# First layer of a two-layer recurrent and attention model: eight dense experts replaced by routed expert tiles, with the step order merged from four streams

## The chip, the cores and the metric

The kernel runs on one core of one Trainium2 chip. The metric is the device time of one execution in microseconds. The engines are TensorE (PE in the profile; its weight loads are PEld), VectorE (DVE), ScalarE (ACT), GpSimd (POOL) and SyncE (SP), which only issues transfers here. Each engine runs its own instructions in the order in which they stand, and semaphores tie the engines together.

## The reference

Sixteen rows (batch entries) of 512 tokens with 128 channels go through two layers. Each layer normalises its input, computes a sequence branch `s` and a gate branch `g`, and adds their product:

```python
x = L0_attn_x
xn = _layernorm(x, axis=-1)
s = _L0_attn_ref(xn, ...)                 # time-mix recurrence (WKV scan)
g = _silu(_L0_ffn_ref(xn, ...))           # attention + FFN, plus a mixture of 8 experts, top 2
x = x + s * g
xn = _layernorm(x, axis=-1)
s = _L1_attn_ref(xn, ...)                 # causal attention, 8 heads
g = _silu(_L1_ffn_ref(xn, ...))           # mixture of 16 experts, top 2, with a capacity
x = x + s * g
return x
```

In the first layer the gate branch is causal attention with 16 heads of 8 dimensions, an FFN of 512 hidden units, and the expert mixture, in which the reference computes every expert for every token and picks two:

```python
probs = jax.nn.softmax(xt @ router_w, axis=-1)
topw, topi = jax.lax.top_k(probs, K)
g = jax.nn.silu(jnp.einsum('td,edh->eth', xt, ew1)) * jnp.einsum('td,edh->eth', xt, ew3)
eo = jnp.einsum('eth,ehd->ted', g, ew2)
sel = jnp.take_along_axis(eo, topi[:, :, None], axis=1)
moe_out = jnp.sum(topw[:, :, None] * sel, axis=1).reshape(b, s, d)
return rmsnorm(moe_out, moe_norm_w)
```

## The kernel before

`build_layer` makes the first layer, `second_layer` the second, one after the other. In `build_layer` the work goes row by row, in a loop over rows: while row r+1 is in its front stage (transposes, router, queries and keys, the eight dense experts, maxima of the scores), row r is in its back stage (exponentials, values, time mix, FFN, output). `plan_of` writes the step list of a stage and `merged` interleaves front and back by the paces in `PACE`. Each engine walks that one list and does its share of each step, so the list sets the order on every engine. Results in PSUM go through six banks, three for each stage, and one each for the expert sum and the values.

Every expert is computed for all 512 tokens of a row (`expert_unit`, `expert_down`: gate, up, down, L547 and L608), and its hidden units are multiplied by the token's weight, zero for experts that were not picked. Scores are taken twice: `max_unit` (L623, masks L626) makes them to find the row maximum, which DVE reduces (L1121), and `scores` (L647, masks L673) makes them again with the maximum subtracted, for ACT's exponential (L866). There are 22 maximum units and 20 exponential units a row, each with two halves of eight heads; queries are held in two stacks in which the other half's partitions are zero, so that each product contracts over all 128 rows. `values` (L687) puts four heads in four column groups of 32. The time mix runs on POOL (`shifted_mix`, L930 to L932), PE, DVE (scans at L1175, L1190 and L1191, reciprocal at L1208) and ACT.

The second layer works differently: it first normalises all sixteen rows, picks two experts for every token, scatters the tokens by indirect transfers to slots sorted by expert (128 issues on POOL, L1848), and runs the experts on quads of four 128-token tiles (`gate_up` L1723, `down` L1732) beside the attention of rows 6 to 12; in rows 13 to 15 it gathers each token's two results (128 issues on POOL, L1880) and forms the output. `second_plan` merges its streams by `side_by_side` and the costs in `COST`.

## Time and profile before

| | us |
|---|---|
| median of three runs (lowest, highest) | 3005.28 (3002.48, 3013.81) |
| profiled execution, its own time | 2995.46 |
| its span | 2993.8 |
| PE busy in the span | 2155.8 (72%) |
| DVE busy | 1702.6 (57%) |
| ACT busy | 1137.9 (38%) |
| POOL busy | 633.6 (21%) |

The busy times are sums over two layers with different limits, so they are read by stage: the first layer ends at about 2183 us. A PE time is the time that the profile models for an instruction, from start to end; matmuls overlap, so what one costs a stream is read from start to start. An f32 product is shown as two instructions. PEclk is the granted TensorE clock as a share of full speed.

### The profile page before, as it was taken

What the parts mean: (1) busy time and instruction counts of PE and PEld (TensorE: products, weight loads), DVE (VectorE), ACT (ScalarE), POOL (GpSimd) and SP (SyncE); (2) the same over time, 40 slices, a digit from 0 to 9 for tenths busy, and PEclk for the clock granted to TensorE, in tenths of its full rate; (3) what the DMA queues carried; (4) which work ended last, traced back from release to release, by engine and by line L of the source; (5) the groups of instructions that cost most, each with busy time, mean ns of one, the idle gap of its engine ahead of it and who ended that gap; (6) DMA issues with size and microseconds to landing.
All of it is one profiled execution on the core that took longest, in us unless ns stands there. A gap on an engine that the chain in (4) does not pass through costs nothing. (4 is left out here: it accounts for less than half of the span.)

```text
span 2993.8 us, 39345 instructions
## 1 busy us (share of the span) xinstructions
PE 2155.8 (72%) x12572; PEld 1146.7 (38%) x12572; DVE 1702.6 (57%) x3407; ACT 1137.9 (38%) x2338; POOL 633.6 (21%) x787
## 2 busy tenths in 40 slices
PE   4778786777778677787867777787645875999653
PEld 1334343333333333343433333333333443767431
DVE  4655665565665556566655656655358652554463
ACT  1234151433415243341514334151433553555443
POOL 1101010110101011010101101010020675444576
PEclk9688898888978888897988888887767997999886
DMA  3010010101001010100101010010030224555443
GB/s 91 5 37 28 25 45 26 36 18 36 28 25 41 30 36 18 36 28 25 45 26 36 18 36 28 25 37 15 16 91 9 68 74 124 172 169 163 117 111 91
DMA packets 117861, 155.95 MB, mean 52 GB/s; under 512 B 14540, under 2 KB 96892, under 8 KB 114396
## 3 DMA queue, kind: packets, MB, share of 16 engines
q1 hardware_dynamic: 70768, 73.42, 7.9%
q0 software_dynamic: 23168, 63.99, 7.5%
q10 hardware_dynamic: 23772, 16.88, 1.8%
q8 instruction: 50, 0.82, 0.1%
q14 instruction: 103, 0.84, 0.1%
HBM read 100.56 MB, written 53.67 MB: 52 GB/s over the span
## 5 line engine op out<-in xcount | busy, mean ns | idle before, releaser
L1121 DVE TENSOR_REDUCE row_max<-front 128x1 f32<-128x512 f32 (+3 forms) x704 | 418.9, 637 | 238.0 <-PE front L626 236.7
L623 PE MATMUL front<-k_stack,q_stack 128*128 128x128 bf16 (+3 forms) x1024 | 265.7, 375 | 314.9 <-DVE row_max L1121 180.1
L866 ACT ACTIVATE probs<-back 128x512 f32<-128x512 f32 x640 | 347.4, 595 | 153.0 <-PE back L673 152.4
L647 PE MATMUL back<-q_stack,k_stack 128*128 128x512 bf16 (+3 forms) x1024 | 221.1, 334 | 120.2 <-ACT probs L866 90.1
L1947 DVE TENSOR_REDUCE row_max_second<-front_second 128x1 f32<-128x512 f32 (+3 forms) x352 | 204.4, 634 | 76.3 <-PE front_second L1632 74.8
L623 PEld LDWEIGHTS front<-k_stack,q_stack 128*128 128x128 bf16 x1024 | 73.8, 101 | 440.3 <-issue 289.2
L915 POOL TENSOR_SCALAR root_of<-ssum 128x4 f32<-128x4 f32 x48 | 11.2, 234 | 1051.1 <-ACT sq L846 1051.1
L1773 ACT ACTIVATE probs_second<-back_second 128x512 f32<-128x512 f32 x320 | 173.3, 593 | 128.7 <-PE back_second L1677 128.6
L823 ACT ACTIVATE hidden_f<-back 128x512 f32<-128x512 f32 x64 | 38.2, 597 | 408.7 <-PE back L547 408.7
L915 POOL TENSOR_SCALAR root_of<-meanvar 128x4 f32<-128x4 f32 x16 | 3.2, 198 | 885.0 <-DVE meanvar L1004 885.0
L647 PEld LDWEIGHTS back<-q_stack,k_stack 128*128 128x128 bf16 x1024 | 88.2, 104 | 251.1 <-issue 139.3
L1652 PE MATMUL back_second<-q_second,k_second 128*128 128x384 bf16 (+3 forms) x512 | 104.7, 321 | 76.0 <-ACT probs_second L1773 47.7
L687 PE MATMUL values_bank<-probs,v 128*32 128x512 f32 (+3 forms) x2048 | 152.7, 439 | 0.0
L1848 POOL DMA_INDIRECT expert_in<-normed_second,slot_id_second x128 | 123.4, 964 | 116.7 <-DVE expert_id_second L2038 75.1
L608 PE MATMUL experts_sum<-hidden_e,we_down 128*128 128x512 f32 x256 | 143.7, 644 | 1.3 <-DVE hidden_e L1111 1.3
L547 PE MATMUL back<-hT,w 128*128 128x512 f32 x256 | 142.9, 688 | 0.7 <-ACT hT L775 0.7
L626 PE MATMUL front<-future_key,identb 128*128 128x128 bf16 (+2 forms) x704 | 139.8, 291 | 0.0
L1629 PE MATMUL front_second<-k_second,q_second 112*128 112x128 bf16 (+3 forms) x512 | 105.5, 315 | 47.5 <-DVE row_max_second L1947 29.6
L547 PE MATMUL front<-xnT,we_gate 128*128 128x512 f32 x256 | 137.4, 619 | 0.0
L1880 POOL DMA_INDIRECT late_second<-expert_out,slot_id_second x128 | 126.6, 989 | 45.9 <-issue 40.1
L547 PE MATMUL front<-xnT,we_up 128*128 128x512 f32 x256 | 132.6, 600 | 3.4 <-DVE split_rest L1027 3.4
L775 ACT ACTIVATE hT<-back 128x512 f32<-128x512 f32 x16 | 9.6, 597 | 328.5 <-PE back L529 328.5
(289 smaller groups left out, 4162.2 us busy)
## 6 DMA issues: line engine op xcount, KB each, us to landing
normed_second<-in_moe_w POOLq DMA_DIRECT2D x144, 192.0 KB, 3.1
qk_scratch<-parts SPq DMA_DIRECT2D x32, 384.0 KB, 3.1
expert_in<-zeros ACTq DMA_DIRECT2D x16, 640.0 KB, 5.1
normed_second<-expert_in POOLq DMA_DIRECT2D x36, 256.0 KB, 3.7
expert_out<-late_second POOLq DMA_DIRECT2D x36, 256.0 KB, 2.8
q_stack<-qk_scratch SPq DMA_DIRECT2D x32, 192.0 KB
k_stack<-qk_scratch SPq DMA_DIRECT2D x32, 192.0 KB
x_in<-in_x SPq DMA_DIRECT2D x16, 256.0 KB, 18.3
```

Of the source, the lines that this page charges most:

```text
L547: pe.matmul(slot.tile[0:rows, :], w, src, start=True, stop=True).then_inc(slot.full, 1)
L608: pe.matmul(SUM.tile[:], we_down[:, e, :], hidden_e[:, e % 2, :], start=(e == 0), stop=last)\
L623: pe.matmul(banks[half][:, c, 0:(i + 1) * P], Q[half][:, j0 + c, i * P:(i + 1) * P], K[:, j0 + c, 0:(i + 1) * P], start=(c == 0), stop=False)
L626: pe.matmul(banks[half][:, :, i * P:(i + 1) * P], identb[:], future_key[:].unsqueeze(1).to_broadcast([P, count, P]), start=False, stop=True)\
L647: pe.matmul(dst, K[:, j, kb * P:(kb + 1) * P], Q[half][:, j, kb * P:T], start=first, stop=False)
L687: mm = pe.matmul(OUT.tile[32 * c:32 * c + 32, kb * P:T], V[:, kb, 4 * g + c, :], src, start=(kb == 0), stop=(kb == 2), skip_group_check=True)
L866: act.activation(probs[:, g % 2, 2 * u + half, :], slot.tile[:], ACT.Exp).then_inc(slot.taken, 1)
L1121: dve.tensor_reduce(row_max[:, i, h0:h0 + heads], src[:, :, 0:(i + 1) * P], AX.X, ALU.max)\
L1773: act.activation(probs[:, g % 2, 2 * u + half, :], back[use].tile[:], ACT.Exp).then_inc(back[use].taken, 1)
L1848: pool.indirect_dma_start(out=xe_dram, out_offset=bass.IndirectOffsetOnAxis(slot_id[:, k, n:n + 1], 0), in_=xn[:, n, :], in_offset=None).t ...
L1880: pool.indirect_dma_start(out=y[:, r % 2, k, i * C:(i + 1) * C], out_offset=None, in_=eo_dram, in_offset=bass.IndirectOffsetOnAxis(slot_id ...
L1947: dve.tensor_reduce(row_max[:, i, h0:h0 + heads], src[:, :, 0:(i + 1) * P], AX.X, ALU.max)\
```

## The change

The first layer is written anew in the manner of the second (`first_layer` with `first_plan`); the second layer stays as it is.

* All rows are normalised first, the router's logits of all rows are kept, and during row 0 DVE picks two experts for every token. POOL then scatters the tokens to slots by 128 indirect transfers. 34 quads of four tiles of 128 tokens (`QUADS`) run beside rows 3 to 12; SP loads each tile and the weights of its expert, whose number it reads from SBUF. In rows 13 to 15, and after them, each row's results are gathered, weighted, normalised and put together with its stored FFN sum and branch (`combine`); there is one buffer for these, so a gather waits for the row before it to be finished.
* `first_plan` merges four streams for every row r by costs (`FIRST_COST`): attention of row r; front of row r+2 and maxima of row r+1; time mix of row r with the FFN of row r-1; and routing, experts or combination. ("rest",) is a step that does nothing and only spaces the others. `drained_in_time` then moves a step forward where more than four front banks would be held.
* Scores: queries and keys of the two halves of the heads lie at partitions 0 to 63 and 64 to 127, and each product contracts over its own half (48 rows, or 51 with the maximum). Masks are added by two products of 64 rows, one for each half of the diagonal block (`row_of`).
* The time mix is written with a relative exponent, its numerator and the residual sums lie on POOL; expert and FFN gates use tanh with two DVE products in place of Silu with one.
* Stacks, maxima and probabilities have their own buffers for two rows; seven units of probabilities are held in a ring.

```diff
-def merged(pace, front, back):
...
-def plan_of(layer, heads, experts, ffn_units):
...
-def build_layer(nc, a, layer, x_src, x_dst, unused_slots, unused_results, cleared):
...
-                def max_unit(n):
...
-                            pe.matmul(banks[half][:, c, 0:(i + 1) * P], Q[half][:, j0 + c, i * P:(i + 1) * P],
-                                      K[:, j0 + c, 0:(i + 1) * P], start=(c == 0), stop=False)
...
-                        pe.matmul(banks[half][:, :, i * P:(i + 1) * P], identb[:],
-                                  future_key[:].unsqueeze(1).to_broadcast([P, count, P]), start=False, stop=True)\
-                            .then_inc(slot[half].full, 1)
...
+def first_plan(rows, heads, quads, ffn_units):
...
+    def attention(r):
+        out = []
+        for g in range(groups * r, groups * r + groups):
+            last_group = g >= 2 and (g - 2) % groups == groups - 1
+            out.append(("exp", g, 0))
+            out += [("turn", g - 2)] if g >= 2 else []
+            out.append(("exp", g, 1))
+            out += [("values", g - 1)] if g else []
+            out += [("v", r)] if g % groups == 0 else []
+            out.append(("exp", g, 2))
+            out += [("attnT", (g - 2) // groups)] if last_group else []
+            out += [("exp", g, 3), ("exp", g, 4)]
+        return out
...
+    def time_mix(r):
+        if r >= rows:
+            return []
+        return [("mix", r, 0), ("mix", r, 1), rest, rest, ("rkvr", r, 0), ("mix", r, 2), ("state1", r), ("rkvr", r, 1), ("state2", r),
+                ("rkvr", r, 2), ("state3", r), rest, rest, ("state4", r), rest, rest, rest, ("state5", r), rest, ("s", r)]
...
+    def combine(r0, r1):
+        out = []
+        for r in range(r0, r1):
+            out += [("gather", r), rest, rest, rest, ("combine1", r), ("combine2", r), rest, rest, ("combine3", r), rest, ("combine4", r)]
+        return out
+    def merge(*streams):
+        return side_by_side(*streams, cost=FIRST_COST)
...
+    quads_in, combined_in = range(3, 13), {13: (0, 4), 14: (4, 8), 15: (8, 13)}
+    for r in range(rows):
+        extra = routing if r == 0 else []
+        if r in quads_in:
+            n = r - quads_in[0]
+            extra = experts(quads * n // len(quads_in), quads * (n + 1) // len(quads_in))
+        elif r in combined_in:
+            extra = combine(*combined_in[r])
+        first = [("stacks", r + 1)] if r + 1 < rows else []
+        first += [*front(r + 2), *maxima(r + 1), *([rest] * 10)]
+        if r + 3 < rows:
+            first.append(("xr", r + 3))
+        order += merge(attention(r), first, time_mix(r) + tail(r - 1), extra)
+        if r == 0:
+            order += [("scatter", n) for n in range(rows)]
+    last, left = groups * rows - 1, 13
+    order += [("turn", last - 1), ("values", last), *combine(left, left + 1), ("turn", last), ("attnT", rows - 1)]
+    order += merge(tail(rows - 1), combine(left + 1, rows - 1)) + combine(rows - 1, rows)
+    return order
...
+def first_layer(nc, a, x_src, x_dst, xe_dram, eo_dram, unused_slots, unused_results, cleared):
+    B, T, C = x_src.shape
+    NB = T // P
+    N = B * NB
+    H, D, DV = 16, 8, 8
+    J, G = H // 2, H // 4
+    E = a["moe_w0"].shape[0]
+    FF = a["w1"].shape[1]
+    NF = FF // P
+    QUADS = (2 * B * T + E * (P - 1)) // P // 4 + 1
...
+                for c in range(heads):
+                    for half in range(2):
+                        rows = slice(64 * half, 64 * half + COPIES * D)
+                        pe.matmul(dst[half][:, c, 0:(i + 1) * P], q[rows, j0 + c, i * P:(i + 1) * P],
+                                  k[rows, j0 + c, 0:(i + 1) * P], start=(c == 0), stop=False)
+                for sub in range(2):
+                    for half in range(2):
+                        rows, key = slice(64 * half, 64 * half + 64), 64 * sub
+                        mm = pe.matmul(dst[half][:, :, i * P + key:(i + 1) * P], row_of[rows, sub, :],
+                                       future_key[rows, sub, key:P].unsqueeze(1).to_broadcast([64, heads, P - key]),
+                                       start=False, stop=(sub == 1))
+                        if sub:
+                            mm.then_inc(bank[half].full, 1)
...
+                for n in range(NB * r, NB * r + NB):
+                    for k in range(2):
+                        pool.indirect_dma_start(out=xe_dram, out_offset=bass.IndirectOffsetOnAxis(slot_id[:, k, n:n + 1], 0),
+                                                in_=xn[:, n, :], in_offset=None).then_inc(scattered, 16)
...
+            def gather(r):
+                if r == 0:
+                    for n in range(2):
+                        pool.wait_ge(ye_stored[n], 16 * ((QUADS + 1 - n) // 2))
+                else:
+                    pool.wait_ge(out_ready, r)
+                for i in range(NB):
+                    for k in range(2):
+                        pool.indirect_dma_start(out=y[:, k, i * C:(i + 1) * C], out_offset=None, in_=eo_dram,
+                                                in_offset=bass.IndirectOffsetOnAxis(slot_id[:, k, NB * r + i:NB * r + i + 1], 0))\
+                            .then_inc(gathered, 16)
```

POOL in the first layer, first rows of the batch. Before, what stands there after a row's last mix are the roots of two norms, and then the next row's mix:

```order
L930 TENSOR_SCALAR mix_a<-xnT,omix 128x512
L931 TENSOR_SCALAR mix_b<-xnT,cols 128x512
L932 TENSOR_TENSOR mix<-mix_b,mix_a 128x512
L915 TENSOR_SCALAR root_of<-meanvar 128x4
L916 TENSOR_TENSOR rstd<-root_of,minus_half 128x4
L915 TENSOR_SCALAR root_of<-ssum 128x4
L916 TENSOR_TENSOR rms<-root_of,minus_half 128x4
```

The changed kernel, from the end of row 0's time mix to the first mix of row 1 (`expert_in` holds the sorted tokens):

```order
L915 TENSOR_TENSOR k_rel_first<-expo_first,v_mix_first 128x512
L917 TENSOR_TENSOR v_mix_first<-expo_first,v_mix_first 128x512
L924 TENSOR_TENSOR rwkvT_first<-expo_first,p_all_first 128x512
L925 TENSOR_TENSOR rwkvT_first<-rwkvT_first,v_mix_first 128x512
L895 DMA expert_in<-normed_first,slot_id_first 17408x128 x128
L907 TENSOR_SCALAR mix_part_first<-xnT_first,omix_first 128x512
L908 TENSOR_SCALAR mix_first<-xnT_first,cols_first 128x512
L909 TENSOR_TENSOR mix_first<-mix_first,mix_part_first 128x512
```

The 128 scatter issues now stand between the time mix of row 0 and that of row 1.

PE in the first layer. Before, in the loop: a score unit of 256 columns, gate and up of an expert, and the values of a group:

```order
L673 MATMUL back_0<-past_query,identb 128x2x128 x2
L547 MATMUL front_0<-xnT,we_gate 128x512 [waits front0_taken_0]
L547 MATMUL front_0<-xnT,we_up 128x512 [waits front1_taken_0]
L687 MATMUL values_bank<-probs,v 32x512 [waits values_bank_taken_0]
L687 MATMUL values_bank<-probs,v 32x512 x3
L687 MATMUL values_bank<-probs,v 32x384 x4
L687 MATMUL values_bank<-probs,v 32x128 x4
L687 MATMUL values_bank<-probs,v 32x256 x4
```

The changed kernel, at the beginning of row 1 (`rk_first` multiplies the first mix of row 1; `back` are exponential units, `front` all else):

```order
L505 MATMUL back_first<-ident_first,attnU_first 128x128 [waits back1_taken_first,out0_taken_first]
L505 MATMUL back_first<-ident_first,attnU_first 128x128 x3
L511 MATMUL front_first<-mix_first,rk_first 128x512 [waits front3_taken_first,mix_ready_first]
L587 MATMUL back_first<-q_first,k_first 128x384 [waits back2_taken_first,back0_taken_first]
L587 MATMUL back_first<-q_first,k_first 128x384
L587 MATMUL back_first<-q_first,k_first 128x128 x2
L615 MATMUL back_first<-past_query_first,row_of_first 128x2x64 x2
L615 MATMUL back_first<-past_query_first,row_of_first 128x2x128 x2
L511 MATMUL front_first<-xnT_first,wq_first 128x512 [waits front0_taken_first,front1_taken_first]
L511 MATMUL front_first<-xnT_first,wk_first 128x512 [waits front2_taken_first]
L641 MATMUL out_first<-probs_first,v_first 32x512 [waits out0_taken_first,back0_taken_first]
```

Ahead of these rows, row 1 has one score unit and one group of transposes. PE then comes to the product with `rk` and waits there for `mix_ready`; behind it stand the row's score units. Products of half the array (L587, L615), of the whole array (L511) and of 32 columns (L641) alternate.

POOL in row 13 of the changed kernel, where the results are gathered (`late` holds them); before, the first layer has no such step:

```order
L929 TENSOR_SCALAR root_row_first<-ssum_first 128x4
L930 TENSOR_TENSOR rms_first<-root_row_first,minus_half_first 128x4
L915 TENSOR_TENSOR k_rel_first<-expo_first,v_mix_first 128x512
L917 TENSOR_TENSOR v_mix_first<-expo_first,v_mix_first 128x512
L953 DMA late_first<-expert_out,slot_id_first 128x128 x8
L924 TENSOR_TENSOR rwkvT_first<-expo_first,p_all_first 128x512
L925 TENSOR_TENSOR rwkvT_first<-rwkvT_first,v_mix_first 128x512
```

A group of eight gathers now stands between the steps of the row's time mix, behind the root of the norm of the sum before it (L929, L930).

## Rows read from the trace of the kernel before

**Rows 1.** Busy time by stage: window, us, busy us of each engine, PEclk, DMA, GB/s.

```profile
150.00:2100.00 1950.00, 1462.49 (x7489) 700.79 (x7488) 1161.89 (x2274) 702.79 (x1483) 197.91 (x242) 0.85 0.09 31
...
2183.00:2329.00 146.00, 79.61 (x440) 52.66 (x441) 107.29 (x268) 55.67 (x118) 28.47 (x39) 0.68 0.21 52
...
2345.00:2457.00 112.00, 91.11 (x803) 54.55 (x802) 61.51 (x124) 60.50 (x111) 85.18 (x89) 0.98 0.25 75
...
2574.00:2748.00 174.00, 157.09 (x1379) 119.75 (x1379) 90.98 (x168) 94.44 (x173) 73.68 (x120) 0.99 0.57 167
...
1120.00:1132.00 12.00, 8.34 (x30) 3.31 (x28) 7.80 (x13) 0.60 (x1) 0.00 (x0) 0.50 0.00 0
```

**Rows 2.** One line of the program, DVE's output sum: duration ns, first and last start.

```profile
L1240 DVE SCALAR_TENSOR_TENSOR x_out<-gate,back x16: 686/687/689, 252.0 to 2181.1; 128x512 f32<-128x512 f32 x16
```

**Rows 3.** Timeline, maxima of the first layer: start us, us, engine, instruction, idle before.

```profile
1122.03 1.29 DVE L1121 TENSOR_REDUCE row_max<-front 128x1 f32<-128x512 f32 x2 [0.64 <-PE front L626]
...
1122.86 1.01 PE L623 MATMUL front<-k_stack,q_stack 128*128 128x512 bf16 x2 [0.77 <-DVE row_max L1121]
...
1124.02 1.29 DVE L1121 TENSOR_REDUCE row_max<-front 128x1 f32<-128x512 f32 x2 [0.71 <-PE front L626]
```

**Rows 4.** Groups by line and shape, 1000 to 2000 us: count, busy us, mean ns.

```profile
L866 ACT ACTIVATE probs<-back 128x512 f32<-128x512 f32 x308 | 167.2, 595 | 72.2 <-PE back L673 71.9
...
L1121 DVE TENSOR_REDUCE row_max<-front 128x1 f32<-128x512 f32 x118 | 76.0, 686 | 69.5 <-PE front L626 69.5
...
L1121 DVE TENSOR_REDUCE row_max<-front 128x1 f32<-128x384 f32 x128 | 65.3, 551 | 16.0 <-PE front L626 15.1
...
L1208 DVE RECIPROCAL t<-expo 128x512 f32<-128x512 f32 x7 | 23.5, 3352 | 0.2
...
L1190 DVE TENSOR_TENSOR_SCAN q_all<-expo 128x512 f32<-128x512 f32 x8 | 9.8, 1226 | 0.3
...
L1137 DVE SCALAR_TENSOR_TENSOR tok_a<-back,rms,norms 128x128 f32<-128x128 f32 x60 | 16.9, 344 | 35.4 <-POOL rms L916 35.4
```

**Rows 5.** Timeline, first layer: a sum on POOL beside one on DVE.

```profile
1062.39 2.08 POOL L932 TENSOR_TENSOR mix<-mix_b,mix_a 128x512 f32<-128x512 f32 x1
...
1063.45 1.57 DVE L1176 SCALAR_TENSOR_TENSOR expo<-o_all,decay 128x512 f32<-128x512 f32 x1
```

**Rows 6.** Timeline of PE, second layer: masks before and after the values step.

```profile
2362.88 0.28 PE L1632 MATMUL front_second<-future_key_second,identb_second 128*128 128x128 bf16 x2
2363.08 2.36 PE L1697 MATMUL out_second<-probs_second,v_second 128*32 128x512 f32 x32
2365.37 0.50 PE L1629 MATMUL front_second<-k_second,q_second 112*128 112x384 bf16 x2
...
2366.15 0.28 PE L1632 MATMUL front_second<-future_key_second,identb_second 128*128 128x128 bf16 x2
2366.27 1.11 PE L1588 MATMUL back_second<-wv_second,turned_second 128*128 128x128 f32 x8
```

**Rows 7.** Timeline of PE, first layer: f32 products of 512 columns, two instructions each.

```profile
1035.96 1.02 PE L547 MATMUL front<-mix,rv 128*128 128x512 f32 x2
1036.82 1.02 PE L547 MATMUL front<-mix,rr 128*128 128x512 f32 x2
```

**Rows 8.** Timeline of POOL, second layer: first and last of 128 scatter issues.

```profile
2329.10 1.24 POOL L1848 DMA_INDIRECT expert_in<-normed_second,slot_id_second  x1 [75.15 <-DVE expert_id_second L2038]
...
2493.09 0.95 POOL L1848 DMA_INDIRECT expert_in<-normed_second,slot_id_second  x1 [0.30 <-issue]
```

**Rows 9.** Timeline, last output row: first of eight gathers, weighing, tanh, last sum.

```profile
2974.17 0.94 POOL L1880 DMA_INDIRECT late_second<-expert_out,slot_id_second  x1 [0.30 <-issue]
...
2985.67 1.28 ACT L1807 ACTIVATE late_second<-late_second,weight_second 128x128 f32<-128x128 f32 x4 [6.65 <-DMA late_second<-expert_out,slot_id_second]
...
2988.16 0.63 ACT L1812 ACTIVATE late_second<-late_second 128x512 f32<-128x512 f32 x1 [1.21 <-DVE late_second L2066]
...
2990.27 0.69 DVE L2083 TENSOR_TENSOR late_second<-late_second 128x512 f32<-128x512 f32 x1
```

1940 lines of the change are left out of this document (942 added, 998 removed).

## Prediction

> **What bounds the kernel now.** I read the busy time by stage first [rows 1]. The first layer holds 0 to 2183 us, the second the other 811. Between 150 and 2100 us PE is busy for 1462 of 1950 us (75%) at a granted clock of 0.85, DVE for 1162 (60%), ACT for 703 (36%), POOL for 198 (10%). No engine is full. The output sums of the sixteen rows stand at 252.0 to 2181.1 [rows 2], so a row takes 1929 / 15 = 128.6 us, of which DVE works 0.60 x 128.6 = 77.
>
> Where a row's time goes is seen in the maxima [rows 3]: two reduces of 0.64 us each, then 0.7 us of DVE idling until PE has made the next pair, 2.0 us a pair. PE in turn waits 0.77 us for a bank and then runs its 512-column pair in 1.01 us; the granted clock of that stretch, 1120 to 1132 us, is 0.50 [rows 1], the lower of the two levels, 1.2 GHz. Two streams in lockstep, each idle for the other.
>
> The second layer already works as the changed first layer will: routed tokens, experts on tiles, streams merged step by step. There the fullest engine (PE) reaches 81% in its plain rows (91.1 of 112 us from 2345 on) and 90% in its rows with expert tiles (157.1 of 174 us from 2574 on) [rows 1].
>
> **The change, part by part**, for the first layer (the second layer's code is the same).
>
> *Removed.* Eight dense experts a row: gate, up and down products of 512 f32 columns, each two instructions and 0.86 us from start to start [rows 7], so some 8 x 3 x 0.86 = 21 us of PE, with their hidden products on DVE. In the new kernel 34 quads of four 128-token tiles do all rows: 136 tiles for 8 x 16 x 4 = 512.
>
> *DVE per row, new.* Maxima: 16 reduces at 0.686, 16 at 0.551, 12 wide ones at the 512-column price [rows 4]: 11.0 + 8.8 + 8.2 = 28.0, as before. Time mix: three scans at 1.23 (3.7), the reciprocal 3.35, five 512-column operations at 0.69 (3.4), and four tensor-by-scalar operations that the trace lacks at this size: between 0.34 (the 128-column row, as if columns cost nothing) and 0.69 (the 512-column one); I take 0.69, same columns, so 2.8. FFN: eight at 0.69 = 5.5, and eight of 128 columns at 0.344 = 2.8. Query and key splits 2 x 0.69 + 1.4 = 2.8; turns and small splits, twelve at 0.2 to 0.3, some 3. Sum 55 us. POOL now also does the numerator and the residual sums, nine two-input operations of 512 columns a row. Where one meets such an operation of DVE both stretch: 2.08 on POOL, 1.57 on DVE [rows 5]. A DVE loss of 0.9 at each of nine would be 8 us, at none 0; such operations are under a quarter of DVE's time, so I take 3. That makes 58 in a plain row, and 3.4 quads x 2 x 0.69 = 5 more where experts run: 63.
>
> *PE per row, new, from start to start at the full clock.* Scores and masks now use 48 to 64 contraction rows, one half of the heads in each half of the array. One after the other, a row's score columns (counted from the code at the pace of [rows 6], 512 columns in 0.21) take 17.1 us, its masks 6.8 x 1.5 = 10.2, since each mask is split in two pieces. No row shows two halves of the array at once; the nearest is the values step: four column groups of 1280 columns each, which one after the other at the pace of a full f32 product (0.86 for 512 columns [rows 7]) would take 4 x 2.15 = 8.6 us, run in 2.29 [rows 6], 3.7 times as fast for four. So between 27.3 (no overlap) and 13.7; at the share of the full gain that the values step reaches, 1.9 times, 14.4. Values 4 x 2.29 = 9.2; thirteen f32 products of 512 columns at 0.86 = 11.2; the other f32 products (values, branch and output projections, FFN down, 7 x 512 columns in pieces of 128) at the same pace 6.2; seven groups of transposes at 0.44 = 3.1. Sum 44. The plan changes between the three array shapes 41.5 times a row. Two masks of 128 columns hold PE 0.12 us before a product of full shape and 0.20 before the narrow values step [rows 6], so a change of shape costs 0.08: 3.3 us a row. PE: 47, and with 3.4 quads of 3 x 0.86 + 0.44 = 3.0 us each: 58.
>
> The Trainium skill, TensorEngine Tiling (Array Packing), Key Properties, says that changing the tiling mode drains TensorE, which speaks against this change. The trace agrees that entering the narrow step costs something, 0.08 us. Were each change to wait out a whole mask product (0.28 us [rows 6]), it would be 11.6 us a row and PE 56 and 66, level with DVE: that is in the second rival's range.
>
> *ACT* 40 exponentials at 0.595 (23.8) and some 20 us of draws, norms and squares: 44, with quads 50. *POOL* 20 us. *SP* carries quad loads (four expert numbers read back for each), branch and sum stores, all behind one another; each is placed far ahead of its user, so I cost it at nothing. Late, a quad load costs what PE then waits, which I put at some 3 us (about what lies between the last gather's issue and its reader, the eighth of the gathers of [rows 9]); the second rival has room for that.
>
> *Length of a row.* DVE is the fullest. At the 90% that the second layer's best rows reach on PE, a row is 64 and 70 us; at the 60% that DVE has in the first layer now, 97 and 105. Here three engines lie at 63, 58 and 50 instead of one leading, so I take less than the 90 and near the 81: 80%, that is 73 and 79.
>
> *Start.* DVE's work until row 0's attention: statistics, first splits and first maxima, some 75 us with the memory sets; DVE was busy for 107 of 146 us in the second layer's start [rows 1], 73%: 100, and 10 until the first loads land: 110. Row 0: 47 us of DVE without the FFN and some 27 of routing at the same share: 98.
>
> *The scatter.* All 128 scatter issues stand on POOL between row 0's time mix and row 1's first mix. They took from 2329.1 to 2494.0 in the second layer [rows 8], 165 us, where POOL had nothing else on the path of the rows then under way. Here PE's eighth step of row 1 is the projection of that mix, and PE is in order: what is queued behind it are all scores and maxima of row 1. ACT, DVE and SP then run dry. I price it at 165 less some 5 us that PE still has: 160.
>
> *The last three rows and the end.* Each of the sixteen sums of results waits for the one before, as there is one buffer. Its chain: eight gathers and their landing, 2974.2 to 2985.7 [rows 9] and 0.3 to the first, 11.8; weighing 1.3, adding 1.2, four squares 1.9, root 1.2, scaling 1.1, sum 0.7, tanh 0.6, three products 2.1 (weighing, tanh and product from [rows 9], the rest as 128- and 512-column operations of [rows 4]), hops 0.7: 22.6. In order, only three of fourteen parts of the other work lie between a gather and its first reader, so ACT and DVE stand for most of the gather. In rows 13 and 14 a quarter row of other work (19 us) per sum, 15 of them after the gather, then makes 11.8 + 15 = 27 if they lie beside the rest of the chain and 11.8 + 10.8 + 15 = 38 if behind it: 31 for eight sums, nearer the first, since they are other steps on other engines; 26 for the other eight with little beside them. 248 + 208 = 456; never under 16 x 22.6 = 362.
>
> *Second layer* 811 as now, and some 6 for clearing 94 semaphores on SP, which no row shows (0 to 10).
>
> *Sum:* 110 + 98 + 160 + 2 x 73 + 10 x 79 + 456 + 817 = 2577, and 2 us around the span as now (2995.46 for a span of 2993.8): 2579. The profiled run lies 10 us (0.3%) under the median of the runs, which the rounding takes in: **2580**.
>
> **The rivals.**
> *The streams fit tightly.* Four streams leave DVE rarely without a full bank: 90%, rows of 64 and 70, sums at 25 us: 105 + 90 + 160 + 128 + 700 + 400 + 815 = 2398. For it: the expert rows of the second layer. Against: there one engine leads by far.
> *The halves of the array take turns, or the clock falls.* PE then needs 13 us more a row, 60 and 71 at full clock, at 0.9 some 67 and 79, above DVE. At 88% rows of 76 and 90: 6 + 110 us, and 20 to 30 for late quad loads and longer last rows: some 2720. For it: no row shows two halves at once; the clock is below 0.9 wherever PE idles often. Against: the values step.
> *Slower than now: in-order handoffs.* With four streams in one order on each engine, one late step holds all. If DVE keeps the 60% it has now, rows are 97 and 105, and if the sums add to the other work instead of lying beside it, 38 and 30 each: 120 + 120 + 165 + 194 + 1050 + 544 + 817 = 3010. So 60% is the point from which nothing is won; below it the kernel is slower. For it: the maxima's lockstep; against: that lockstep is just what the merging breaks up.
> *The scatter hides after all* (PE finds enough before it needs the mix): 2580 - 130 = 2450. Against it the order of instructions.
>
> **How the numbers follow.** Forecast 0.53, tight streams 0.22, PE bound 0.15, scatter hidden 0.05, handoffs 0.05. The range runs from the tight case to a little beyond the PE case, with the bounds of the sums (362 to 544) and of the rows in it: 2390 to 2770. The measurement tells about 0.5% from nothing. Faster by more than that 0.95, within it 0.01, slower 0.04.
>
> **What would show it.** In the profile after: the second layer's part still 811 to 820 us; a hole of about 160 us at 200 to 370 us, in which POOL issues 128 scatters and PE, DVE and ACT are idle; rows 3 to 12 at 70 to 90 us with DVE about 80% busy and ahead of PE; the pair of score products of the two halves starting almost together; sixteen gathers some 25 to 31 us apart. I am wrong if DVE is under 65% in rows 3 to 12, if PE is the fuller engine there, if the hole is missing, or if the gathers follow in under 24 or over 35 us.

## The result

The changed kernel takes 2873.84 us (median of four runs, 2871.48 to 2881.79) against 3005.38 (3002.48 to 3013.81): the ratio is 0.9563, with a 95% interval of 0.9535 to 0.959. So it is faster, but by 132 us, less than a third of the 425 forecast, and the time lies outside the range given (2390 to 2770). The profiled execution has a span of 2880.0 us.

On the page of the kernel after, the span in 40 slices of 72 us (tenths busy; PEclk in tenths of full speed):

```profile
PE   2750056476777787677767444542275867989663
...
DVE  4580055374465556446545536442459544555463
...
PEclk8565577787887887788788666766567988999876
```

The empty slices, the fourth and fifth, are the scatter's hole. In the ninth to the twenty-first, the rows with experts, PE is at six to eight tenths and DVE at four to seven: PE is the fuller engine, the other way round than the prediction had it. The windows view of the same kernel by stage (window, us, busy us of PE, PEld, DVE, ACT and POOL, PEclk, DMA share, GB/s), to be read beside [rows 1]:

```profile
663.90:1469.80 805.90, 592.01 (x5061) 365.43 (x5062) 440.48 (x758) 351.12 (x730) 165.38 (x180) 0.81 0.24 77
218.00:370.00 152.00, 1.97 (x8) 1.57 (x8) 0.55 (x2) 0.83 (x2) 113.00 (x119) 0.50 0.17 60
1576.80:2060.00 483.20, 212.59 (x1540) 112.36 (x1540) 212.07 (x422) 159.28 (x457) 202.70 (x221) 0.66 0.28 87
2070.00:2880.00 810.00, 568.25 (x4476) 392.84 (x4476) 430.71 (x905) 367.75 (x718) 410.19 (x510) 0.84 0.37 108
```

A row is counted here from its first exponential on ACT to that of the next. The first of these lines is rows 4 to 11: 805.9 / 8 = 100.7 us a row, PE 592.0 / 8 = 74.0 of them (73%), DVE 55.1 (55%), at a granted clock of 0.81. The prediction had 79 us, PE 58, DVE 63. By stage:

| | predicted us | measured us |
|---|---|---|
| start, to the first exponential | 110 | 127.3 |
| row 0 | 98 | 88.2 |
| hole and row 1 | 233 | 241.1 |
| row 2 | 73 | 86.6 |
| rows 3 to 12 | 790 | 1033.6 |
| from row 13 to the second layer | 462 | 489.6 |
| second layer | 811 | 813.6 |

Of the 303 us between the sum of the prediction (2577) and the span, 244 lie in the ten rows with experts. What ends PE's idle time there, in the waits view of PE from 663.9 to 1469.8 us (us in total, times, longest):

```profile
PE front_first L559 <- DMA k_first<-qk_first: 69.6, 8, 9.8
PE front_first L559 <- DVE row_max_first L1026: 46.6, 29, 4.9
PE back_first L587 <- ACT probs_first L772: 43.7, 37, 1.9
PE front_first L505 <- ACT xr_first L743: 18.5, 8, 2.7
PE front_first L505 <- DVE row_max_first L1026: 10.3, 5, 2.1
```

The longest wait is one that no term of the sum had: in each of the eight rows PE stands 8.7 us for the stacks of queries and keys. One such place in the timeline, first SP, then PE (start, us, engine, instruction, idle before):

```profile
1065.51 3.88 SPq L440 DMA_DIRECT2D q_first<-qk_first  x6
1069.43 3.74 SPq L440 DMA_DIRECT2D k_first<-qk_first  x6
```

```profile
1083.89 1.12 PE L511 MATMUL front_first<-mix_first,rr_first 128*128 128x512 f32 x2
1093.31 0.61 PE L559 MATMUL front_first<-k_first,q_first 48*128 48x512 bf16 x2 [8.30 <-DMA k_first<-qk_first]
```

SP issues the twelve transfers of the next row's stacks in 7.7 us, once the row before has made its last scores, since the stacks have buffers for two rows. The last is issued at 1073 us and the data are there at 1093, 20 us later; PE has come to the maxima at 1085.

### The profile page after: what moved, and what is told of

Its sections match the earlier page's. It is cut to its first block and busy times, and to the rows that moved or that the text cites. A ratio compares the mean times of both kernels' runs of the same rounds, so it can differ in the third digit from the quotient of the medians.

```text
span 2880.0 us, 40611 instructions
## 1 busy us (share of the span) xinstructions
PE 1757.6 (61%) x14232; PEld 1104.3 (38%) x14232; DVE 1432.2 (50%) x2776; ACT 1119.9 (39%) x2408; POOL 1016.2 (35%) x1174
## 3 DMA queue, kind: packets, MB, share of 16 engines
q1 hardware_dynamic: 132160, 132.87, 14.9%
## 5 line engine op out<-in xcount | busy, mean ns | idle before, releaser
L772 ACT ACTIVATE probs_first<-back_first 128x512 f32<-128x512 f32 x640 | 347.1, 596 | 530.1 <-PE back_first L615 527.6
L1026 DVE TENSOR_REDUCE row_max_first<-front_first 128x1 f32<-128x512 f32 (+3 forms) x704 | 409.8, 634 | 281.9 <-PE front_first L564 275.9
L559 PE MATMUL front_first<-k_first,q_first 48*128 48x128 bf16 (+3 forms) x1024 | 164.3, 368 | 309.7 <-DMA k_first<-qk_first 145.2
L587 PE MATMUL back_first<-q_first,k_first 51*128 51x512 bf16 (+3 forms) x1024 | 153.0, 360 | 173.6 <-ACT probs_first L772 169.4
L1890 DVE TENSOR_REDUCE row_max_second<-front_second 128x1 f32<-128x512 f32 (+3 forms) x352 | 204.6, 634 | 80.3 <-PE front_second L1575 79.6
L641 PE MATMUL out_first<-probs_first,v_first 128*32 128x512 f32 (+3 forms) x2048 | 185.1, 511 | 0.2 <-ACT probs_first L772 0.2
L929 POOL TENSOR_SCALAR root_row_first<-ssum_first 128x4 f32<-128x4 f32 x48 | 9.7, 202 | 470.6 <-ACT sq_first L816 470.5
L953 POOL DMA_INDIRECT late_first<-expert_out,slot_id_first x128 | 124.6, 974 | 129.7 <-DVE late_first L1226 91.1
L895 POOL DMA_INDIRECT expert_in<-normed_first,slot_id_first x128 | 122.8, 959 | 79.5 <-issue 41.5
L942 POOL DMA_DIRECT2D expert_out<-late_first x34 | 27.4, 807 | 316.2 <-ACT late_first L725 316.0
L511 PE MATMUL front_first<-hT_first,w_first 128*128 128x512 f32 x256 | 132.7, 645 | 7.8 <-DVE row_max_first L1026 2.9
L587 PEld LDWEIGHTS back_first<-q_first,k_first 51*128 51x128 bf16 x1024 | 44.0, 104 | 242.3 <-issue 210.9
L511 PE MATMUL front_first<-mix_first,rk_first 128*128 128x512 f32 x32 | 28.1, 979 | 159.9 <-POOL mix_first L909 159.9
L564 PE MATMUL front_first<-future_key_first,row_of_first 64*128 64x128 bf16 (+3 forms) x1408 | 124.3, 260 | 0.0
L615 PE MATMUL back_first<-past_query_first,row_of_first 64*128 64x128 bf16 (+2 forms) x1280 | 119.2, 267 | 0.0
```

The lines of the kernel that those rows point to most:

```text
L511: pe.matmul(bank.tile[:], w, src, start=True, stop=True).then_inc(bank.full, 1)
L559: pe.matmul(dst[half][:, c, 0:(i + 1) * P], q[rows, j0 + c, i * P:(i + 1) * P], k[rows, j0 + c, 0:(i + 1) * P], start=(c == 0), stop=False)
L587: pe.matmul(dst, k[rows, j, kb * P:(kb + 1) * P], q[rows, j, kb * P:T], start=first, stop=False)
L641: mm = pe.matmul(bank.tile[32 * c:32 * c + 32, kb * P:T], V[:, kb, 4 * (g % G) + c, :], src, start=(kb == 0), stop=(kb == 2), skip_group_c ...
L772: act.activation(probs[:, (5 * g + u) % UNITS, half, :], back[use].tile[:], ACT.Exp).then_inc(back[use].taken, 1)
L1026: dve.tensor_reduce(row_max[:, i, h0:h0 + heads], src[:, :, 0:(i + 1) * P], AX.X, ALU.max)\
```

## The experiments

All times are medians of timed runs. The kernel before had medians of 3009 to 3011 us beside them (3005 beside the changed kernel), so differences under some 5 us against 2874 are not read. For all of them the same eight rows, 4 to 11, were read from the windows and the waits of PE:

| kernel | median us | row us | PE busy | wait for stacks | other waits of PE | DVE busy | clock |
|---|---|---|---|---|---|---|---|
| changed kernel | 2873.8 | 100.7 | 74.0 | 8.7 | 18.0 | 55.1 | 0.81 |
| e1 1 KB pieces | 2974.8 | 106.4 | 73.5 | 14.9 | 18.0 | 55.1 | 0.80 |
| e2 later maxima | 2824.8 | 96.2 | 73.7 | 1.9 | 20.7 | 57.6 | 0.83 |
| e4 quad loads once | 2859.2 | 99.3 | 74.2 | 7.2 | 18.0 | 55.1 | 0.81 |
| e5 dimensions outside | 2764.0 | 93.1 | 73.3 | 0 | 19.8 | 55.4 | 0.83 |
| e6 no quads | 2731.0 | 88.3 | 60.0 | 10.0 | 18.3 | 50.5 | 0.79 |
| e7 half the reduces | 2789.1 | 94.3 | 70.6 | 8.7 | 15.1 | 43.4 | 0.84 |
| e8 filled wait | 2888.1 | 101.1 | 80.3 | 1.0 | 19.8 | 55.0 | 0.85 |
| e11 products twice | 2930.3 | 105.0 | 81.8 | 6.1 | 17.1 | 55.2 | 0.84 |
| e9 = e5 and e3 | 2644.8 | 93.1 | 73.3 | 0 | 19.8 | 55.3 | 0.83 |
| e10 = e9, front apart | 2714.2 | 101.0 | 73.9 | 7.1 | 20.0 | 55.3 | 0.83 |
| e13 = e9, products twice | 2711.3 | 99.9 | 80.8 | 0 | 19.0 | 55.5 | 0.87 |
| e14 = e9, half the reduces | 2570.6 | 88.4 | 71.2 | 0 | 17.2 | 43.9 | 0.86 |
| e15 = e9, no masks of maxima | 2638.0 | 93.0 | 71.0 | 0 | 22.0 | 55.3 | 0.82 |
| e18 = e9, one value block | 2585.4 | 87.5 | 67.0 | 0 | 20.5 | 55.3 | 0.83 |

### Why the stacks are late: e1, e5, e2, e4

**e1**, rows of 1 KB instead of 8 KB in DRAM.

```diff
-qk_dram = nc.dram_tensor("qk_first", [B, 2, PARTS, P, T], ...)
+qk_dram = nc.dram_tensor("qk_first", [B, 2, PARTS, P, T + 32], ...)[..., 0:T]
-src = src.rearrange("s (d j) t -> s d (j t)", d=D)
+src = src.rearrange("s (d j) t -> s d j t", d=D)
```

> Only the copy of queries and keys in DRAM is laid out otherwise: 32 empty columns behind each 512, so that the twelve stack transfers of a row move pieces of 1 KB instead of 8 KB; every order of instructions stays. In the changed kernel the last stack transfer is issued some 20 us before the first product of the maxima can start, the DMA share in those 20 us is 0.1 to 0.2 of sixteen engines, and PE waits 6 to 10 us in 12 of the rows for it (145 us with the wait of row 14 and the two at the start). Theory A (the stacks land late because few engines carry the 8 KB pieces): they land within 10 us, the wait is gone, and with it the stretch at a granted clock of 0.50 behind it (10 us a row, of which up to 4 are lost): 9 to 13 us a row less, 13 rows, some 2730 to 2760. Theory B (the transfers are late because SP issues them late, or the landing is slow whatever the pieces): the wait stays, 2860 to 2890. Theory C (the wait only takes in idle time that the hand-offs between PE, DVE and ACT would cost anyway): the wait is gone, and the rows keep over 95 us: 2820 to 2860.

100 us slower, which none of the three theories had. SP's part of the timeline shows why:

```profile
1113.90 10.15 SPq L440 DMA_DIRECT2D q_first<-qk_first  x6
1124.10 15.35 SPq L440 DMA_DIRECT2D k_first<-qk_first  x6
```

Issuing the same twelve transfers now takes 25.5 us, since the 192 rows of 8 KB have become 1536 pieces. The landing did come sooner after the last issue, 9 us after it (PE's wait ends at 1148.2 us). So issue and landing have prices of their own. The miss still measures something: the wait grew by 6.2 us a row and the row by 5.7.

**e5**, the same rows of 8 KB and the same number of transfers, in another order of the two outer indices.

```diff
-src = src.rearrange("s (d j) t -> s d (j t)", d=D)
+src = src.rearrange("s (d j) t -> d s (j t)", d=D)
 if not step and n > 1:
-    src = src.to_broadcast([n, D, J * T])
+    src = src.to_broadcast([D, n, J * T])
```

> The twelve stack transfers of a row move the same rows of 8 KB, with the eight dimensions as the outer index of each transfer and the copies as the inner one (the stacks' partitions then stand in another order, the same in queries and keys). Number of transfers, their sizes and all orders of instructions stay. In the changed kernel the last stack transfer is issued at 463 us for the second row's maxima and lands only 18 to 28 us later at a DMA share of 0.1; with rows of 1 KB the landing came 9 us after the issue, but issuing the twelve took 25 us of SP instead of 8. Theory A (how the pieces spread over the sixteen engines decides the landing): issuing stays at 8 us, the landing comes within 12 us of it, PE's wait falls under 2 us, 6 to 10 us a row less: 2740 to 2800. Theory B (rows of 8 KB land late in any order): the wait stays at 8 to 9 us, 2860 to 2890.

Theory A holds: 110 us less, and of the waits only those at the start and in row 14 are left. The strips of the DMA view show the cause (40 slices, tenths of the sixteen engines busy). In the changed kernel, from the issue of k at 459 us on for 22 us:

```profile
DMA  1331262213221122111111116999511111111111
```

In e5, from the issue of q at 442 us on for 14 us:

```profile
DMA  9996993446813554664454456355545521000000
```

One to three tenths of the engines carry the stacks in the first (the 9s are the store of the next row's parts), and PE's wait for them ends at 480.7 us, 18 us after the last issue; mostly four to six tenths in the second, behind its first seven slices, done some 4 to 5 us after the last issue ends (449.75 us). With the copies as the outermost index of a transfer (four of the twelve have three, four two, four only one), few engines take part. The Trainium skill, DMA: Bandwidth & Descriptors, section Why a DMA increments its semaphore by 16 and not by 1, states the rule: a transfer runs on the largest number of engines, up to 16, that divides the sizes of the outermost dimensions (those of size one left out) of both its ends, so on 3 or 2 for the transfers with several copies, and on 8 with the dimensions outermost. The two strips agree with it (one to three tenths of sixteen engines against four to six); which engines took part is not read from them.

**e2**, the order instead of the transfer.

```diff
-first += [*front(r + 2), *maxima(r + 1), *([rest] * 10)]
+first += [*front(r + 2), *([rest] * 5), *maxima(r + 1), *([rest] * 5)]
```

> Five of the ten steps that only space the stream of a row now stand between its front and its maxima instead of behind the maxima; nothing else moves. In the changed kernel a row's stream is 54 units of cost in 100 us, so the maxima begin some 9 us later, about the wait of PE for the stacks (8 to 9 us a row). Theory A (that wait holds up PE and all behind it): exponentials of the running row fill the 9 us, the wait falls under 2 us, 7 to 12 us a row less in 13 rows: 2720 to 2790. Theory C (the rows are set by hand-offs, the wait takes in idle time): within 30 us of 2874. A third outcome: the maxima now end too late for the next row's exponentials, which wait for the maximum to come back through DRAM (8 us from the last reduce to the landing in the changed kernel): then the gain is given back at the row's end, and ACT shows a wait of some us before the first exponential of each row.

49 us less, between the first two theories; the wait falls from 8.7 to 1.9 us and the row by 4.5, since the other waits grow by 2.7. What grows is PE's wait for the exponentials, from 43.7 to 66.8 us in the eight rows. The third outcome it is not: ACT's idle time before the first exponential of each of these rows is 1.0 us in both kernels.

**e4**, the loads of quads after the third left out.

```diff
 def load_quad(q):
+    if q >= 3:
+        return
...
-pe.wait_ge(tile_loaded[q % 3], 16 * 5 * (q // 3 + 1))
+pe.wait_ge(tile_loaded[q % 3], 16 * 5)
```

> Left out: the loads of tiles and expert weights from the fourth quad on; PE, ACT, DVE and POOL do all their work on the data of the first three quads. This takes from SP 31 x 5 transfers and the read of 124 expert numbers, in which SP stands for 4 to 10 us a quad, and from the DMA engines 31 x 1.02 MB. The prediction had these at some 3 us a row and no effect on other transfers. If they are what makes the stacks late: PE's wait for the stacks falls under 3 us in rows 3 to 12 and these rows to some 90 us, 2760 to 2790. If the stacks are late for their own reason: the wait keeps its 8 to 9 us (row 2, without quads, has 9.0 too), the rows lose 0 to 4 us each, 2835 to 2874.

15 us less, 1.4 a row: the stacks are late for their own reason. So with e5, e2, the changed kernel and e1 the wait goes 0, 1.9, 8.7, 14.9 us, and the row 93.1, 96.2, 100.7, 106.4: from end to end nine tenths of the wait is length of the row.

### The hole: e3

```diff
+if r in (1, 2):
+    extra = [("scatter", n) for n in range(32 * (r - 1), 32 * r)]
...
-if r == 0:
-    order += [("scatter", n) for n in range(rows)]
```

> The 128 scatter issues are put in 64 steps of two, 32 beside row 1 and 32 beside row 2, instead of all between row 0 and row 1. In the changed kernel they take 213 to 377 us, in which PE is busy for 2 of 152 us. If the hole is the price of this one place: rows 1 and 2 carry 64 issues each of 1.27 us (81 us of POOL beside some 20 of its own), so they take about 100 us instead of 75 and 87, the hole of 164 us is gone, and the time falls by 164 - 40 = some 120 us: 2740 to 2770. If the mixes of rows 1 and 2, queued behind scatters, hold PE as long in small pieces as the one hole did: less than 40 us gained, 2835 or more.

2749.2 us, 125 less, as expected: rows 1 and 2 take 91.5 and 104.0 us instead of 241.1 and 86.6, and row 3 is 9 us longer. **e9** joins it with e5:

> Two edits that were measured one by one, together: the dimensions as the outer index of the stack transfers (110 us less than the changed kernel) and the scatter in 64 steps beside rows 1 and 2 (125 us less). They touch different rows, so if both causes are what they seem, the gains add: 2874 - 235 = 2639, 2625 to 2655. If POOL's scatters in rows 1 and 2 delay what the quicker stacks would gain there: 2660 to 2680.

2644.8: the two gains add, within 6 us.

### What sets a row without the stalls: e6, e7, e8, e10, e11, e13, e14, e15, e18

**e6**, the quads' work left out.

```diff
 def experts(q0, q1):
+    return [("dn", q) for q in range(q0, q1)]
...
-"xe": ..., "gu": ..., "dn": down / gate / draw_tile / expert_hidden
```

> Left out: the experts' loads, transposes, products, tanh and hidden products; POOL still stores 34 tiles of old contents, and the gathers and sums stay. Rows 4 to 12 take 100.6 us in the changed kernel, row 2, without quads, 86.6. The prediction put 63 - 58 = 5 us of DVE at 80%, some 6 us a row, on the quads. If that is right, rows 3 to 12 fall to 93 to 95: 2800 to 2820. If PE's work at its granted clock is what the quads add (in one row of the trace their transposes and products hold PE for some 19 us): rows of 82 to 88, 2690 to 2760.

The quads cost 12.5 us a row, twice the 6 of the prediction; PE's busy time falls by 14.0, DVE's by 4.6. In the windows of e6, rows 4 to 11:

```profile
630.90:1336.90 706.00, 480.19 (x4304) 269.15 (x4304) 404.05 (x704) 306.15 (x648) 164.12 (x180) 0.79 0.13 48
```

**e7**, half the reduces left out on DVE.

```diff
+if half:
+    dve.sem_inc(front[use].taken, 1)
+    continue
 dve.tensor_reduce(row_max[:, i, h0:h0 + heads], ...)
```

> Left out: the maxima's reduces of the second half of the heads (22 of 44 a row, 14 us of DVE); DVE only hands the bank back, and the exponentials run with a maximum of zero there. If DVE sets the pace while maxima run (it is 80 to 90% busy in these stretches, and PE waits 5.7 us a row for its reduces): rows shorten by 8 to 14 us, 2690 to 2770. If PE sets it with its 74 us a row and the hand-offs around it: 0 to 4 us a row, 2820 to 2875.

Between the two: 11.7 us of DVE less make the row 6.4 shorter, 3.4 of it in PE's own busy time, as the granted clock rises to 0.84.

**e8**, PE kept at work during the wait.

```diff
+if r == 2 or r > 3:
+    for _ in range(8):
+        pe.matmul(bank[0].tile[:], ident[:], w1[:], start=True, stop=True)
 pe.wait_ge(stacks_loaded[r % 2], 16 * 12 * (r // 2 + 1))
```

> Ahead of PE's wait for the stacks stand eight products of 512 f32 columns into the bank that the first maximum will overwrite, 6.9 us at the full clock, in rows 2 and 4 to 15; they fill the wait of 8 to 9 us and compute nothing that is used. In the changed kernel the wait is followed by some 10 us at a granted clock of 0.50. If that fall follows from the idle wait: the stretch after it shows 0.9 or more, 4 to 5 us a row less in twelve rows, 2810 to 2830. If the clock does not recover, or PE's pace does not matter there: 2865 to 2890.

Nothing is won: 14 us slower, the row 0.4 longer. The windows of the ten us behind the wait, of one row in the changed kernel and of the same row in e8:

```profile
1093.30:1103.30 10.00, 7.88 (x70) 4.48 (x70) 9.08 (x13) 4.17 (x8) 2.53 (x2) 0.55 0.06 20
```

```profile
1105.50:1115.50 10.00, 6.14 (x71) 3.62 (x70) 9.37 (x14) 4.34 (x8) 2.53 (x2) 0.83 0.05 17
```

The clock recovers only in part: these ten us have 0.75 to 0.83 in five of the eight rows and 0.51 to 0.55 in three (the 0.85 of the table is the mean of whole rows and holds the filling products). Where it does, PE makes 71 products in place of 70, and DVE is busy for 9.4 of the ten us in place of 9.1. So DVE sets the pace at the head of the maxima, where steps of the time mix (over 4 us) stand on it among the reduces (5.0 us), and a quicker PE gains nothing there. Nor does the low clock need the wait: in e5, which has none here, the first ten us of the maxima show 0.58 to 0.66.

**e10**, the front of row r+2 as a stream of its own on top of e9.

```diff
-first += [*front(r + 2), *maxima(r + 1), *([rest] * 10)]
+first += [*([rest] * 4), *maxima(r + 1), *([rest] * 6)]
+ahead = [*front(r + 2), *([rest] * 8)]
```

> Both edits as before, and the front of row r+2 in a stream of its own, so that the maxima of row r+1 (60% of a row before) are spread over some 75% of it. In the kernel with the quick stacks a row takes 93 us, the maxima 62 of them with PE and DVE at two thirds each and waiting for each other; in the rest of the row DVE is at 20 to 50%. Theory D (a row is two stretches, one of them held by the exchange between PE and DVE): with the maxima spread, rows 3 to 12 fall to 82 to 87: 2530 to 2580. Theory P (PE's 74 us with its share of waits set the row wherever the maxima stand): within 15 us of the kernel without this edit. A loss would say that more than four front banks are wanted at a time.

70 us slower, by another mechanism than expected: the maxima now start before even the quick stacks have landed, and the wait is back at 7.1 us. The other waits stay at 20.0, so spreading the maxima did not lower them; that this refutes theory D is argued only, since the run mixes two things.

**e11** and **e13**, the quads' products done twice, on the changed kernel and on e9.

```diff
-for t in range(4):
+for t in [0, 1, 2, 3] * 2:
     mm = pe.matmul(...)
```

> The changed kernel with the gate, up and down products of the quads done twice into the same banks (same results); ACT, DVE, POOL and SP do what they did. In one row of its trace these products hold PE for 8 + 6 = 14 us. The quads cost 12.6 us a row in the chip's count. If that is PE's time on the path: rows 3 to 12 grow by 11 to 14 us each, 2980 to 3015. If it is the hand-offs that a quad adds on ACT, DVE and the four front banks, and PE has room (26 us idle a row): 0 to 4 us a row, 2875 to 2915.

> The kernel with both edits (stack dimensions, scatter spread; 2645 us, rows 4 to 11 of 93.1 us) with the quads' products done twice: some 14 us of PE a row at the clock of that stretch, nothing for the others. In the changed kernel the same addition made PE busy 7.6 us a row longer, since the granted clock rose from 0.81 to 0.84, and the row 5 us longer, while the wait for the stacks fell by 3. Theory P (PE's busy time is on the path): 7 to 9 us a row more, ten rows, 2715 to 2735. Theory H (exchanges between engines set the row, PE has 20 us of room): 0 to 4 us a row, 2645 to 2685.

e11 lies between its theories, since the longer row also gives the stacks time to land (the wait falls to 6.1). Without that wait, in e13, PE is 7.5 us a row longer busy and the row 6.7 longer, just under theory P's 7 to 9. The windows of rows 4 to 11, e5 (the same rows as e9) and e13:

```profile
629.40:1374.50 745.10, 586.53 (x5061) 361.23 (x5062) 442.91 (x758) 350.68 (x729) 168.48 (x180) 0.83 0.28 84
```

```profile
526.40:1325.30 798.90, 646.66 (x5709) 430.91 (x5710) 444.15 (x758) 351.98 (x729) 168.28 (x180) 0.87 0.28 78
```

**e14**, the reduces halved on e9, and **e15**, PE's mask products of the maxima left out on e9.

```diff
-for sub in range(2):
-    for half in range(2):
-        mm = pe.matmul(dst[half][:, :, i * P + key:(i + 1) * P], row_of[rows, sub, :], ...)
```

> The kernel with both edits, without the maxima's reduces of the second half of the heads (left out: 22 of 44 reduces, 14 us of DVE a row; zero stands for these maxima). With the late stacks the same cut took 6 us from a row. Theory P: 2 to 4 us a row, by the waits of PE for reduces (6.3 us a row) that shorten, 2585 to 2615. Theory H: the maxima's stretch, 62 us of a row, shortens by more once the stacks no longer delay it, 8 to 12 us a row, 2455 to 2520.

> The kernel with both edits, without the mask products of the maxima (left out: 88 products, some 7 us of PE a row, so the maxima run over later keys too); DVE, ACT and POOL do what they did. Theory P: 5 to 7 us a row less in all sixteen rows, 2530 to 2565. Theory H: 0 to 3 us a row, 2595 to 2645.

e14: 4.7 us a row, between P and H and nearer P, again partly by the clock (0.86). e15: 0.1 a row, inside theory H's range and against P. PE's busy time fell by only 2.3 of the expected 7, and its other waits grew by 2.2:

```profile
513.50:1257.40 743.90, 567.82 (x4357) 334.44 (x4358) 442.47 (x758) 351.20 (x729) 167.58 (x180) 0.82 0.29 84
```

**e18**, a larger cut on PE alone.

```diff
-for kb in (0, 1, 3, 2):
+for kb in (0,):
```

> The kernel with both edits (2645 us), with only the first of four blocks of keys in the values step (left out: 24 of its 32 groups of products, 768 of 1280 columns a group), so that the step takes some 1.0 us instead of 2.36, four times a row; 5.5 us of PE a row less, spread over the row, and nothing less on the other engines. Theory P: 4 to 5.5 us a row less, 16 rows, 2555 to 2590. Theory H, or a clock that gives the cut back as it gave back part of the addition: 0 to 2 us a row, 2610 to 2650.

PE 6.3 us a row less, the row 5.6 shorter, 59 us in all, as theory P had it:

```profile
509.90:1209.80 699.90, 536.24 (x4293) 336.58 (x4293) 442.04 (x758) 350.78 (x729) 167.15 (x180) 0.83 0.31 89
```

So theory P holds upward and downward for products that are spread over the row (e13, e18). It does not hold for the maxima taken alone: a quicker PE at their head (e8) and fewer of their products (e15) gain nothing, fewer reduces on DVE (e14) gain 4.7 us. That DVE holds PE in all of the maxima, as it does in their first ten us, is argued. The columns of the table add up to the row because the waits are what PE's busy time leaves of it; what the table finds is that the waits other than that for the stacks stay between 15 and 22 us, whatever is added or left out.

### The last rows and the best version: e12, e16, e17

**e12**, two buffers for the gathered results and what is loaded with them, on e9, with the gather of row r+1 ahead of the sum of row r.

```diff
-y = late[:, 0:1024]...
+ys = [late[:, 0:1024]..., room[:, 0:2, :]]
...
-    pool.wait_ge(out_ready, r)
+    pool.wait_ge(out_ready, r - 1)
```

> Both edits (stack dimensions, scatter spread), and two buffers for the gathered results, the stored FFN sum and the branch, so that the gather and loads of the next row are issued before the sum of the row at hand. With one buffer, from row 13 to the second layer 469 us pass in the kernel with the quick stacks, 29 us for each of the sixteen sums, 12 of them from the first gather's issue to the landing. If the one buffer sets this time: the landing lies beside the sum before, 6 to 10 us a sum less, 2480 to 2545. If the in-order work of three rows sets it in rows 13 and 14 and only the last six sums gain: 30 to 60 us less, 2580 to 2610. In row 14 PE also waits 15 to 27 us for stacks that stand on SP behind a load that waits for the sum before; that should go too.

2582.3, 62 less than e9: 27 in rows 13 and 14, 36 in row 15 and after. That is 3.9 us for each of the sixteen sums, a third of the 12 from issue to landing: the second outcome by its number. That the order of the other work sets the rest is argued.

**e16** and **e17** start from e12.

```diff
-out = [("ld", 0), ("ld", 1)] if q0 == 0 else []
+out = [("ld", 0), ("ld", 1), *([rest] * 7)] if q0 == 0 else []
```

e16 also puts the store of a sum behind the first step of the next; e17 instead has `front(r + 2) or [rest] * 12` ahead of the maxima.

> The kernel with two buffers for the results (2582 us), and two moves in the order: seven spacing steps between the loads of the first two quads and the first use (PE waits 29.4 us there in row 3, which takes 119 us instead of 93), and the store of a finished sum one step later on SP, so that SP does not stand for the sum (PE waits 16 us for stacks behind it in row 14). If both waits are on the path: 20 to 26 and 8 to 15 us less, 2540 to 2555. If they only take in idle time: 2570 to 2590.

> The kernel with two buffers (2582 us), seven spacing steps between the loads of the first two quads and their use (measured: row 3 from 119 to 97 us), the store of a sum in its old place, and twelve spacing steps ahead of the maxima that run beside row 14, where no front of a later row stands between the issue of the stacks and their use (PE waits 16 us there). First quad 20 us less, row 14 8 to 15 us less if its wait is on the path: 2545 to 2555; 2560 to 2570 if the exponentials of row 14 gain nothing from it.

e16: 2564.0. Row 3 falls from 119.3 to 97.5 us, but the wait in row 14 stays at 16.2, so the place of the store was not its cause, and rows 13 and 14 grow by 9.5 us. e17: 2555.7, the wait gone; row 14 has no front between the issue of its stacks and their use. But row 14 takes 108.5 us against 109.0 in e12: its wait only took in idle time, and most of what e17 gains on e12 lies in rows 3 and 4 (25.8 us). At 0.8494 of the kernel before (0.8467 to 0.8521) it has the lowest time of all versions run, 8 us under e16, which is hardly more than the spread of one kernel's runs.

## Why the prediction was wrong, step by step

**The length of a row with experts, the step that failed.** "DVE is the fullest ... 80%, that is 73 and 79." PE was the fullest, and it also waited for stacks that the sum did not have. Three things were off.

* *PE at the full clock.* The products were counted well: 58 us at full clock against 74.0 x 0.81 = 60. But the 58 were set beside 63 us of DVE as if both were times of this kernel, while [rows 1] shows a granted clock of 0.85 in the first layer. PE at the granted clock is 74 us, DVE measured 55.1, so PE is fullest. The share of 80% came out, but for another engine than the one it was chosen for, which is luck in part: in e5 PE is busy 73.3 of 93.1 us, 79%. That is 14 us a row, some 140 in all. e13 and e18 show that PE's busy time is on the path almost one for one where products are spread over the row.
* *SP "costed at nothing".* The text named quad loads and stores, and left out the stacks; nothing in it set their issue (7.7 us) and landing (20 us) against the front that stands between. Price by e5: 110 us, 82 of them in rows 3 to 12 (1033.6 to 951.8).
* *"Each is placed far ahead of its user"* is wrong for the first quad too. In row 3 of the changed kernel PE waits once

```profile
PE front_first L505 <- DMA normed_first<-in_moe_w: 29.4, 1, 29.4
```

and e16 prices it at 22 us of row 3. With the 140 and the 82 this makes up the 244 us of the ten rows.

Of the four signs by which the prediction would call itself wrong, two came true: DVE is under 65% in these rows (55%), and PE is the fuller engine. The hole and the mean distance of the gathers were as it said.

**DVE, 63 predicted, 55.1 measured.** Three terms account for 5 to 6 of the 8 us. The 44 reduces take 25.7 us a row and not 28.0: each lasts as long as was taken, but back to back they overlap (128 of 0.683 us, 87 together, hold DVE for 80.4). The four tensor-by-scalar operations, taken at the upper bound of 0.69, take 2.4 us a row and not 2.8. Of the 3 us for POOL beside DVE some 0.4 are there: POOL's sums take 1.27 us, not the 2.08 of [rows 5], and one of the four operations takes 1.50 us instead of 0.48 where it meets a sum of POOL's mix, in three of the eight rows. In the lines by shape of rows 4 to 11 of the changed kernel, and in its timeline:

```profile
L1026 DVE TENSOR_REDUCE row_max_first<-front_first 128x1 f32<-128x512 f32 x128 | 80.4, 683 | 87.3 <-PE front_first L564 86.8
...
L915 POOL TENSOR_TENSOR k_rel_first<-expo_first,v_mix_first 128x512 f32<-128x512 f32 x8 | 10.1, 1267 | 33.4 <-ACT expo_first L799 33.4
...
L1133 DVE TENSOR_SCALAR expo_first<-k_rel_first,cols_first 128x512 f32<-128x512 f32 x8 | 6.9, 862 | 0.0
...
L1132 DVE TENSOR_SCALAR expo_first<-k_rel_first,decay_first 128x512 f32<-128x512 f32 x8 | 4.3, 536 | 0.3
```

```profile
673.35 0.48 DVE L1133 TENSOR_SCALAR expo_first<-k_rel_first,cols_first 128x512 f32<-128x512 f32 x1
777.40 1.50 DVE L1133 TENSOR_SCALAR expo_first<-k_rel_first,cols_first 128x512 f32<-128x512 f32 x1
```

**The halves of the array, right.** PE's timeline at the full clock, and two score products of 512 columns in the second layer of the kernel before, which are not split into halves:

```profile
1009.69 0.39 PE L559 MATMUL front_first<-k_first,q_first 48*128 48x512 bf16 x2
1009.91 0.25 PE L564 MATMUL front_first<-future_key_first,row_of_first 64*128 64x128 bf16 x4
1010.09 0.38 PE L698 MATMUL front_first<-normed_first 128*128 128x128 f32 x1
```

```profile
2362.44 0.60 PE L1629 MATMUL front_second<-k_second,q_second 112*128 112x512 bf16 x2
2362.88 0.28 PE L1632 MATMUL front_second<-future_key_second,identb_second 128*128 128x128 bf16 x2
```

Before, two such products hold PE for 0.44 us from start to start, one after the other. After, two hold it for 0.22, one product's time, so one half runs beside the other; the 1.9 taken was careful. The masks, 192 columns a half, take 0.18 us up to a product of full shape; at the same pace 192 columns are 0.08, so the change of shape costs at most 0.10, near the 0.08 taken. The drain that the Trainium skill names (TensorEngine Tiling (Array Packing), Key Properties) shows here as no more than that.

**The scatter, right.** PE waits once for the first mix of row 1:

```profile
PE front_first L511 <- POOL mix_first L909: 159.9, 1, 159.9
```

160 were predicted; e3 shows that it was this place, at 125 us net.

**The sums of results, nearly right.** The first gather of the first, the ninth and the sixteenth sum, in POOL's timeline:

```profile
1577.55 1.09 POOL L953 DMA_INDIRECT late_first<-expert_out,slot_id_first  x1 [0.28 <-POOL mix_first L909]
...
1844.41 1.07 POOL L953 DMA_INDIRECT late_first<-expert_out,slot_id_first  x1 [0.28 <-POOL mix_first L909]
...
2036.16 1.06 POOL L953 DMA_INDIRECT late_first<-expert_out,slot_id_first  x1 [0.16 <-issue]
```

That is 33.4 us a sum for the first eight and 27.4 for the others; 31 and 26 were predicted. With e5, which frees PE of a part, the stretch is 475 us. What the one buffer costs e12 bears out only in part: a second one takes 3.9 us off a sum, a third of the 11.8 that the chain has for the gather; what holds the sums then is not shown.

**Start, row 0, second layer.** 17 more, 10 less, 3 more. In the start PE waits 17.4 us for the first stacks. Row 0's 74 us at a share of 73% are 101, not the 98 of the sum, which changes nothing. No row showed the 6 us for clearing semaphores; in the changed kernel the second layer's first instruction stands 8.5 us behind the issue of the first layer's last store, and the landing of that store lies in them too.

**The rivals.** Taken by its row, the case that came nearest is the slow clock (PE above DVE), with 67 and 79 us of PE at a clock of 0.9; the clock was 0.81, and the late stacks came on top. The halves did not take turns. The handoffs' row of 105 us looks like the measured 100.7, but by its mechanism (DVE at 60% of 63) it is refuted: DVE has 55 us, and work added to PE or taken from it moves the row (e13, e18).

What stays open: the 18 to 20 us of PE's other waits a row (8.1 for reduces, 5.5 for exponentials, 2.3 for the normalised row, 2.1 for other DVE steps in the changed kernel) did not change with the place of the maxima in e10, where the stacks' wait was back; no clean run separates them. It also stays open how much of a row the reduces on DVE set: e14 takes 11.4 us from DVE and 4.7 from the row.
